# Outlook stage: smaller pieces of TensorE work, a fourth transfer, and the residual added on VectorE

### What does this kernel compute?

```python
x = x + _L0_conv_ref(_gn(x), ...)       # outlook attention
x = x + _L1_conv_ref(_gn(x), ...)       # shifted-window attention

def _L0_conv_ref(x_map, W_attn, b_attn, W_v, b_v, W_proj, b_proj):
    a = x_map @ W_attn + b_attn                          # 6 heads x 9 taps
    a = softmax(a.reshape(B, H * W, heads, k * k), axis=-1)
    v = x_map @ W_v + b_v
    vp = pad(v, 1 on each side)
    patches = stack([vp[:, i:i + H, j:j + W, :] for i in range(k) for j in range(k)], axis=3)
    y = einsum('bpKhd,bphK->bphd', patches, a)           # 9 products, summed
    return y @ W_proj + b_proj
```

### Which lines change?

The blocks of PE work for the next chunk and for the projection are cut into smaller pieces, one or two behind each replication. The projection no longer starts with an identity matmul on the input, except in the last chunk of a pair; instead one DVE operation per tile (`scalar_tensor_tensor`) reads the projection from PSUM, adds the bias and the input, and writes the result, which ScalarE did before (without the input). Taps 6 and 7 are added by a fourth transfer in all chunks but the last, and GpSimd has one sum fewer. DVE's softmax, statistics and split operations move to other places among its products. The last chunk gets matmuls whose result is not used (`stay_warm`) in its free places, and the first chunk a few.

```diff
-MERGES = 3
+MERGES = 4
...
-SUM_ORDER = (0, 2, 6, 8, 4, 7)
-FREED = {0: 1, 2: 1, 6: 2, 3: 3, 4: 4, 7: 5}
+FREED = {0: 1, 2: 1, 3: 2, 4: 3, 6: 4}
...
+            def logits_part(G, part, bank):
+                if part == 0:
+                    pe.wait_ge(xn_ok, ONE + T * (G + 1))
+                    pe.wait_ge(a_kept, ONE + 2 * G)
+                    mm(P[LO, bank, 0:CT], wa_s[:, 0, :], xn[:, 0, :], start=True, stop=False)
+                    mm(P[HI, bank, 0:CT], wa_s[:, 2, :], xn[:, 2, :], start=True, stop=False)
+                else:
+                    mm(P[LO, bank, 0:CT], wa_s[LO, 1, :], xn[LO, 1, :], start=False, stop=True)
+                    mm(P[HI, bank, 0:CT], wa_s[HI, 1, :], xn[HI, 1, :], start=False, stop=True).then_inc(l_mm, 1)
             def logits(G, bank):
-                pe.wait_ge(xn_ok, ONE + T * (G + 1))
-                pe.wait_ge(a_kept, ONE + 2 * G)
-                mm(P[LO, bank, 0:CT], wa_s[:, 0, :], xn[:, 0, :], start=True, stop=False)
-                mm(P[HI, bank, 0:CT], wa_s[:, 2, :], xn[:, 2, :], start=True, stop=False)
-                mm(P[LO, bank, 0:CT], wa_s[LO, 1, :], xn[LO, 1, :], start=False, stop=True)
-                mm(P[HI, bank, 0:CT], wa_s[HI, 1, :], xn[HI, 1, :], start=False, stop=True).then_inc(l_mm, 1)
+                logits_part(G, 0, bank)
+                logits_part(G, 1, bank)
...
+            def values_halves(bank):
+                mm(P[:, bank, 0:CT], wv_s[LO, 1, 0:128], xn[LO, 1, :], start=True, stop=False)
+                mm(P[:, bank + 2, 0:CT], wv_s[HI, 1, 64:192], xn[HI, 1, :], start=True, stop=False)
+            def values_outer(j, bank):
+                col = 64 if j else 0
+                mm(P[:, bank + j, 0:CT], wv_s[:, j, col:col + 128], xn[:, j, :], start=False, stop=True
+                   ).then_inc(v_mm, 1)
+            def values_square(bank):
+                mm(P[:, bank + 1, 0:CT], mid[:, 3, :], xn[:, 1, :], start=True, stop=False)
+            def values_rest(bank):
+                mm(P[LO, bank + 1, 0:CT], wv_s[:, 0, 128:192], xn[:, 0, :], start=False, stop=True)
+                mm(P[HI, bank + 1, 0:CT], wv_s[:, 2, 0:64], xn[:, 2, :], start=False, stop=True).then_inc(v_mm, 1)
...
+                def prepare(c, n):
+                    G = G0 + c
+                    if n < 2:
+                        logits_part(G + 1, n, SOFT_BANK)
+                    elif n == 2:
+                        pe.wait_ge(a_kept, ONE + 2 * G + 2)
+                        pe.wait_ge(x1_kept, ONE + T * (G - 1 if c else G))
+                        values_halves(V_BANK)
+                    elif n == 3:
+                        turn_logits(G + 1, SOFT_BANK)
+                    elif n == 4:
+                        values_square(V_BANK)
+                    elif n == 5:
+                        values_outer(0, V_BANK)
+                        values_rest(V_BANK)
+                    elif n == 6:
+                        values_outer(2, V_BANK)
+                    elif n == 11:
+                        turn_weights(G + 1, 0, SOFT_BANK)
+                    elif n == 12:
+                        if c > 0:
+                            pe.wait_ge(x1_kept, ONE + T * (G - 1) + 1)
+                        else:
+                            pe.wait_ge(v_kept, ONE + T * (G + 2))
+                        turn_weights(G + 1, 1, V_BANK)
+                def project(c, n):
+                    G = G0 + c
+                    if n == 8:
+                        if c < LAST:
+                            pe.wait_ge(v_kept, ONE + T * (G + 2))
+                        pe.wait_ge(x1_kept, ONE + T * (G - 1))
+                        project_halves(c - 1)
+                    elif n == 9:
+                        project_outer(0)
+                    elif n == 10:
+                        project_outer(2)
+                        project_middle(c - 1, 0)
+                    elif n == 11:
+                        project_middle(c - 1, 1)
                 def outlook(c):
-                    G = G0 + c
-                    more = c < CHUNKS - 1
                     for n in range(NOPS):
                         reps(c, n)
-                        if more:
-                            if n == 0:
-                                logits(G + 1, SOFT_BANK)
-                            elif n == 1:
-                                pe.wait_ge(a_kept, ONE + 2 * G + 2)
-                                pe.wait_ge(x1_kept, ONE + T * (G - 1 if c else G))
-                                values_wide(V_BANK)
-                            elif n == 2:
-                                turn_logits(G + 1, SOFT_BANK)
-                            elif n == 4:
-                                values_middle(V_BANK)
+                        if c < LAST:
+                            prepare(c, n)
+                        elif n not in (8, 9, 10, 11):
+                            stay_warm(2, SOFT_BANK)
                         if c > 0:
-                            if n == 5:
-                                pe.wait_ge(v_kept, ONE + T * (G + 2 if more else G + 1))
-                                pe.wait_ge(x1_kept, ONE + T * (G - 1))
-                                residual(c - 1, (0,))
-                            elif n == 6:
-                                residual(c - 1, (2, 1))
-                            elif n == 7:
-                                project_halves(c - 1)
-                            elif n == 8:
-                                project_outer(0)
-                            elif n == 9:
-                                project_outer(2)
-                            elif n == 10:
-                                project_middle(0)
-                            elif n == 11:
-                                project_middle(1)
-                        if more:
-                            if n == 12:
-                                turn_weights(G + 1, 0, SOFT_BANK)
-                            elif n == 13:
-                                if c > 0:
-                                    pe.wait_ge(x1_kept, ONE + T * (G - 1) + 1)
-                                else:
-                                    pe.wait_ge(v_kept, ONE + T * (G + 2))
-                                turn_weights(G + 1, 1, V_BANK)
+                            project(c, n)
+                        elif n >= 8 and n not in (11, 12, 13):
+                            pe.wait_ge(v_kept, ONE + T * (G0 + 2))
+                            stay_warm(2, V_BANK)
...
+                        keep_values(G + 1, c + 1, 2, V_ORDER[2], V_BANK)
+                        if c + 1 < LAST:
                             normalize(G + 2, c + 2)
                         back(G + 1, 0, SOFT_BANK)
-                    if c > 0:
-                        keep_x1(c - 1, 0)
-                    if more:
                         back(G + 1, 1, SOFT_BANK)
-                    if c > 0:
-                        keep_x1(c - 1, 1)
-                        keep_x1(c - 1, 2)
-                    if more:
                         keep_weights(G + 1, c + 1, 0, SOFT_BANK)
...
+                    elif top == 7 and c > 0:
+                        dve.wait_ge(merged[3], 16 * ((CHUNKS - 1) * i + c))
...
+                def keep_x1(c, n):
+                    j = P_ORDER[n]
+                    dve.wait_ge(o_mm, ONE + T * (G0 + c) + n + 1)
+                    chunk = xa[:, j, c * ROWS:(c + 1) * ROWS, 0:W]
+                    nc.vector.scalar_tensor_tensor(
+                        out=chunk, in0=P[:, V_BANK + j, 0:CT].rearrange("p (r n) -> p r n", n=W),
+                        scalar=bias[:, 1, j:j + 1], in1=chunk, op0=ALU.add, op1=ALU.add).then_inc(x1_kept, 1)
                 def outlook(c):
                     G = G0 + c
                     more = c < CHUNKS - 1
                     for n in range(NOPS):
                         product(c, n)
-                        if c >= 2 and n < T:
-                            stat_x1(c - 2, n)
+                        if c >= 2 and n in (0, 3, 5):
+                            stat_x1(c - 2, (0, 3, 5).index(n))
+                        if c > 0 and n in (10, 11, 12):
+                            keep_x1(c - 1, n - 10)
                         if more:
-                            if n == 3:
+                            if n == 4:
                                 soft_max(G + 1, SOFT_BANK)
-                            elif n == 4:
+                            elif n == 5:
                                 soft_shift(G + 1, SOFT_BANK)
                             elif n == 6:
                                 soft_sum(G + 1, SOFT_BANK)
-                            elif n in (7, 9, 11):
-                                soft_split(G + 1, (n - 7) // 2, SOFT_BANK)
+                            elif n in (7, 8, 9):
+                                soft_split(G + 1, n - 7, SOFT_BANK)
...
-                        add(c - 1, 2)
-                        add(c - 1, 3)
+                        add(c - 1, 1, 8)
```

(99 more changed lines are left out.)

### What did one profiled run look like?

The page is one execution under the profiler, slowest core; times in us unless marked ns, Lnnn a source line. Parts: engine busy times, 40 slices in busy tenths (PEclk is TensorE's granted clock), DMA queues, the critical chain, the costliest instruction groups (busy, mean ns, idle before and its releaser), DMA issues.

```text
span 4106.8 us, 107056 instructions
## 1 busy us (share of the span) xinstructions
PE 3542.4 (86%) x39508; PEld 1954.8 (48%) x39508; DVE 2790.4 (68%) x4865; ACT 1897.6 (46%) x4034; POOL 2527.0 (62%) x1878
## 2 busy tenths in 40 slices
PE   4889978899788997889978899788997899978998
PEld 3336643366434663346633466335662356523565
DVE  2767757677576775857757577585776767667676
ACT  2325643355433554336633455334653255532555
POOL 0757737577375773757737577375764767556674
PEclk8989989899798997989979899798998999988998
DMA  3432214322242222422224222341223422134121
GB/s 73 88 71 67 77 47 88 66 63 75 52 88 60 70 70 62 90 55 75 72 54 88 52 75 70 63 90 46 76 68 68 81 59 77 53 78 85 50 76 56
DMA packets 199422, 284.55 MB, mean 69 GB/s; under 512 B 18136, under 2 KB 177368, under 8 KB 198872
## 3 DMA queue, kind: packets, MB, share of 16 engines
q0 software_dynamic: 24192, 115.62, 14.4%
q1 hardware_dynamic: 168992, 160.51, 13.2%
q10 hardware_dynamic: 5688, 1.11, 0.2%
HBM read 45.97 MB, written 38.54 MB: 21 GB/s over the span
## 4 chain that ended last, share of the span: by engine, by line
PE 58%; issue 14%; DVE 11%; ACT 9%; POOL 5%; DVEq 1%; ACTq 0%; DMA 0%; POOLq 0%
PE P L292 5%; PE P L294 5%; PE P L409 4%; PE P L582 4%; PE P L599 4%; PE P L553 4%; PE P L415 3%; DVE prod L1237 3%; PE P L295 3%; PE P L532 3%; PE P L301 3%; PE P L535 2%; PE P L300 2%; PE P L617 2%; POOL sp__70 L1522 2%
## 5 line engine op out<-in xcount | busy, mean ns | idle before, releaser
L1237 DVE TENSOR_TENSOR prod<-P,vpad 128x896 f32<-128x896 f32 (+1 forms) x784 | 807.2, 1048 | 343.8 <-PE P L409 342.2
L1515 POOL TENSOR_TENSOR sp__70<-sp__70,mx 128x588 f32<-128x588 f32 x512 | 599.9, 1172 | 622.2 <-DVE mx L1309 621.9
L1522 POOL TENSOR_TENSOR sp__70<-sp__70,rc 128x588 f32<-128x588 f32 x512 | 600.3, 1172 | 54.6 <-DVE rc L1319 54.6
L409 PE MATMUL P<-at,sel 108*128 108x448 bf16 x1512 | 453.9, 384 | 131.4 <-DVE prod L1237 71.2
L1438 POOL DMA_DIRECT2D prod<-prod x168 | 148.7, 885 | 660.3 <-DVE prod L1237 649.9
L1299 DVE TENSOR_TENSOR sp__70<-P,relb 128x196 f32<-128x196 f32 x512 | 184.7, 361 | 498.0 <-PE P L553 497.7
L974 ACT ACTIVATE pt<-P 98x294 f32<-98x294 f32 x1024 | 430.2, 421 | 200.6 <-PE P L582 197.8
L1453 POOL TENSOR_TENSOR psum_p<-psum_p,prod 128x1344 f32<-128x1344 f32 x152 | 461.8, 3038 | 11.9
L582 PE MATMUL P<-ident,sp__70 113*98 113x113 f32 x3072 | 399.2, 267 | 49.0 <-POOL sp__70 L1522 36.3
L1316 DVE TENSOR_REDUCE sm<-sp__70 128x12 f32<-128x588 f32 x512 | 387.3, 756 | 44.0 <-ACT sp__70 L964 43.9
L582 PEld LDWEIGHTS P<-ident,sp__70 113*98 113x98 f32 x3072 | 329.9, 131 | 145.4 <-POOL sp__70 L1522 71.8
(11 more groups left out here) (185 smaller groups left out, 7507.8 us busy)
## 6 DMA issues: line engine op xcount, KB each, us to landing
prod<-prod POOLq DMA_DIRECT2D x168, 672.0 KB, 5.3
vbd<-vs SPq DMA_DIRECT2D x512, 147.0 KB
xin<-in_x SPq DMA_DIRECT2D x126, 336.0 KB, 4.0
out<-ot SPq DMA_DIRECT2D x184, 168.0 KB, 2.2
out<-ot SPq DMA_DIRECT2D x80, 84.0 KB
wn<-in_L_conv_qkv_weight SPq DMA_DIRECT2D x2, 432.0 KB, 6.4
wno<-in_L_conv_proj_weight SPq DMA_DIRECT2D x2, 144.0 KB, 6.5
self<-in_sel ACTq DMA_DIRECT2D x3, 91.1 KB
```

What stands on the lines that cost most here:

```text
L409: last = mm(P[:, 2 * (n % 2) + b, 0:CT], sel[:, k, :], at[:, col:col + CT], start=True, stop=True)
L1237: tt(by_row(dst), by_row(P[:, b:b + len(op), 0:CT]), val, ALU.mult).then_inc(prod_ok, 1)
L1515: tt(per_head(sp_[:, b, :]), per_head(sp_[:, b, :]), spread(mx[:, b, :]), ALU.subtract).then_inc(t_sub, 1)
L1522: tt(per_head(sp_[:, b, :]), per_head(sp_[:, b, :]), spread(rc[:, b, :]), ALU.mult).then_inc(p_norm, 1)
```

### How long did it take before?

| what | value |
|---|---|
| median of 3 runs | 4110.46 us (4110.16 to 4110.85) |
| the profiled execution | 4108.7 us, span 4106.8 us |
| PE busy | 3542.4 us, 86% of the span |
| DVE busy | 2790.4 us, 68% |
| ScalarE busy | 1897.6 us, 46% |
| GpSimd busy | 2527.0 us, 62% |
| products on DVE (L1237), of two tiles mostly | 784, mean 1048 ns |
| sums on GpSimd (L1453) | 152, mean 3038 ns |
| identity matmuls on PE (L415) | 336, mean 604 ns |
| `x1` out of PSUM on ScalarE (L898) | 168, mean 635 ns |

### What happened to the run time?

Run time went down by 3.9%.

The kernel takes 3948.08 us (3946.65 to 3949.05, 4 runs) where the kernel before takes 4110.31 us: 162.2 us less, a ratio of 0.9605 (95% interval 0.9589 to 0.9622). The profiled execution has a span of 3944.9 us against 4106.8.

What follows compares the result with a forecast made beforehand. DVE was taken to bound the stage at 21.80 of 24.60 us, with GpSimd's loop close beneath. A gain of 2.3 us in six chunks of eight pairs, 110 us, gave about 4000 us, range 3955 to 4070.

Steps and rivals of the forecast that it cites:

- The bound: Middle chunk: PE and DVE take turns at PSUM banks; after the change DVE limits at 21.80 of 24.60 us, PE some 18.5.
- a wait for ScalarE: Middle chunk: PE waits 1.98 us for ScalarE to empty the value banks ahead of the first identity matmul.
- the gain per chunk: Outlook stage: 2.3 us saved in each of six of an image pair's seven chunks, times eight pairs, 110 us.
- the cap: Middle chunk: DVE's load of 21.80 us in a stretch of 24.60 lets a chunk give back at most 2.8 us.
- The added work: DVE in a middle chunk: three more operations of 0.62 us each, 1.86 us, raising its load from 19.94 to 21.80.
- The discount for GpSimd: Middle chunk: GpSimd's loop may hold back part of the gain, so 2.3 us is taken of at most 2.8.
- One chunk stood for six: Outlook stage: one middle chunk of 23.58 us gives the 2.3 us gain used for six chunks of each pair.
- The last chunk, forecast as even: Seventh chunk of a pair: no preparation there, and DVE's added work roughly eats its saving.
- its loop on GpSimd of 21 us: GpSimd per chunk: four sums of 13.3 us, four issues and a wait for the second transfer, estimated 21 us.
- The forecast's way to a slower kernel: Queued transfers make GpSimd's loop 24.5 us, a chunk loses 0.9, kernel about 4155; slower by over 0.2% had chance 0.08.

### Why the forecast had the direction but too small a gain

**The main cause.** The forecast was 4000 us, with a range of 3955 to 4070; measured were 3948.1 where the kernel before takes 4110.3. DVE sets the pace of this stage, and it lost its time to PE's long blocks. With PE's preparation put back in blocks, and all else of the change kept, the kernel took 4071.0 us. That is 123 of the 162 us. The pieces are worth this much only together with the fourth transfer: with three transfers they bring 53 us (4066.3 us with blocks, 4013.4 with small pieces). In the whole kernel DVE's products waited 342.2 us for PE before and 116.9 after, while DVE's own work grew by 61.6 us: 225.3 - 61.6 = 163.7 us.

**The bound was right.** The forecast said that PE and DVE alternate, that DVE's idle time lies behind blocks of PE work and a wait for ScalarE, and that DVE would become the limit. A middle chunk is now 20.67 us with DVE busy 20.43 and PE 17.77.

**The step that failed is the gain per chunk.** The forecast took 2.3 us in each of six chunks of a pair, nothing in the seventh, times eight pairs: 110 us. On average over the pairs the four middle chunks gave 2.89 us each, the first two 3.51 and 4.74, and the last lost 0.56. Two terms were too small. Neither alone would have put the time below 3955 us.

**The gain of a middle chunk: 2.3 us forecast, 2.9 measured, 19 us in all.** The forecast let DVE carry 19.94 + 1.86 = 21.80 us of 24.60, which caps the gain at 2.8 us, and took off 0.5 us for GpSimd. The stretch of 24.60 us was one microsecond longer than the chunk, but this nearly cancels: exactly cut, DVE was busy 18.97 of 23.58 us, and with 1.86 more the cap is 2.75. The added work is what was over-counted. The three additions last 0.67 us each, but busy DVE rose by 1.46 us, and by 1.30 against the run with the identity matmuls put back (20.43 against 19.13). Neighbouring operations overlap by some 0.08 us, which explains a part of this; the rest was not taken apart. The discount for GpSimd had no counterpart in the trace. So 2.75 + 0.40 is 3.15, of which 0.24 us stayed idle. The Trainium skill ("VectorE: DVE Perf Modes", The DRAIN you can't avoid) says that a next operation that isn't held starts before the pipeline of the one ahead has emptied; the trace agrees, with additions that start 1.00 us after a product of 1.08.

**One chunk stood for six: 29 us.** The first two chunks of the pair shown were longer before (24.28 and 25.06 us) though DVE had less to do in them (17.36 and 17.38 us, no statistics): it was idle 6.9 and 7.7 us, not 4.6. The granted clock was 0.71 and 0.91 there, and a block at the lower clock level keeps DVE waiting longer: in the second of them the logits' matmuls lasted up to 1.01 us instead of 0.59. Over all pairs these chunks gave back 8 x (3.51 + 4.74 - 4.6) = 29 us more than the forecast had for them. The last chunk, forecast as even, lost 4 us in all, and 8 us of the gain lie outside of the chunks. Together 19 + 29 - 4 + 8 = 52 us, by which the forecast of 4000 us was too high.

**The clock is a smaller part than the pieces, but not nothing.** Without the spare matmuls the first two chunks of a pair ran at granted clocks of 0.77 and 0.92 on average, as before (0.73 and 0.92), and still took 20.54 and 21.75 us instead of 23.84 and 24.99. In the first of them the pieces carry this: with the blocks back it took 23.40 us at the same 0.77. In the second, the blocks bring back 1.97 of the 4.74 us (22.22 us at 0.94, against 20.25); the rest comes from the other parts of the change. Without the spare matmuls the kernel took 3953.4 us, 5 us more, the net of 21 us more in the outlook chunks and 15 less elsewhere. The last chunk still pays for it: at a granted 0.92 it takes 20.59 us, while in two pairs of the run with the blocks back the same code ran at 1.00 and took 18.94, less than the 20.03 of before (at 0.76). A last chunk at 1.00 in each pair would save some 13 us (8 x 1.65, an estimate).

**The fourth transfer was read as a risk and was a condition.** The forecast compared its loop on GpSimd of 21 us with DVE's load and discounted the gain; it did not work out the loop of three transfers and five sums at the new pace. With that loop put back alone the kernel took 4013.4 us, 65 us more: PE then waited 72.9 us (8.6 with four transfers) for the finished sum before the projection, and the replications stood behind it. While the blocks are there the fourth transfer brings nothing (4071.0 us with it, 4066.3 without). The forecast's way to a slower kernel, four transfers that queue up, did not come about: a transfer still lands after 5.3 us, and the list of waits has no wait of a product for GpSimd.

**Moving the addition was the smallest of the three.** With the identity matmuls and ScalarE's copy put back alone the kernel took 3974.7 us, 27 us more. Beside the small pieces PE's 2.7 us of identity matmuls mostly fit into time in which PE waits anyway: a middle chunk was 1.06 us longer. Beside the old blocks and with three transfers, the additions on DVE, the new order of the softmax steps and the spare matmuls together brought 44.7 us; of these the share of the additions wasn't separated.

**Open.** The order of the softmax steps on DVE came with all runs, so its own share isn't known. The shares above depend on the order in which the parts are put in: small pieces first 84 us, then the transfer 52, then the additions 27. The time outside of the outlook chunks differs by up to 28 us between the traces of these kernels, and what moves it isn't known; the shares of the additions and of the spare matmuls are no larger than that. Why the granted clock falls in some chunks of the runs with blocks and not in others was not followed either.

### What carries over to other kernels?

Where two engines hand buffers to each other in turns, an average of free time on the feeding engine says little: what counts is the longest piece of other work between two hand-overs, against what the fed engine has in hand. Cut that work to the length of one or two of its operations first; then ask which third engine's loop is the next limit at the new pace, since its relief is worth nothing before and can be large after (here nothing and 52 to 65 us). And read the gain from every kind of chunk, the first and last too, with stretches cut exactly at chunk boundaries.

### What was unexpected of the hardware?

What the granted clock cost depended on the chunk. With small pieces a first chunk at 0.75 took 20.68 us and one at 0.89 took 20.58, which is next to nothing. But a second chunk at 0.92 took 21.67 and one at 1.00 took 20.08, and a last chunk at 0.92 took 20.59, where one at 1.00, in the run with the blocks back, took 18.94. The Trainium skill ("TensorE: Matmul & The Clock Gate", What's actually happening) says that activity releases the throttle; the trace agrees, as a few spare matmuls in DVE's shadow raised the granted clock of that chunk from 0.75 to 0.89 and that of the next from 0.92 to 1.00.

With a third more accumulating transfers the DMA engines were 68% busy in a middle chunk instead of 45%, and neither the landing time (5.3 us) nor the length of a GpSimd sum (3036 ns against 3038) changed.
